# Two moves in a two-layer attention and expert kernel: the order of maxima among the key tiles of layer 2, and the last load of expert rows on SyncE's queue

## The chip, the core and the metric

The kernel runs on one core of a Trainium2 chip. The metric is the device time of one execution in microseconds. Before the change, three runs took 955.63, 950.43 and 952.44 us; their median is 952.44. One more execution was taken by the hardware profiler.

## What is computed

The input is an image of 32 x 32 positions with 384 channels, that is N = 1024 tokens. Three parts follow one another, each added to the tokens:

```python
x = x + _L0_conv_ref(_gn(x), ...)        # attention, 12 heads of 32, with biases for row and column distance
t = t + _L1_attn_ref(_ln_t(t), ...)      # attention, 12 heads of 32, no bias: "layer 2" here
t = t + _L1_ffn_ref(_ln_t(t), ...)       # 8 experts, each token goes to the best 2
```

```python
scores = jnp.einsum('bhqd,bhkd->bhqk', q, k) / d ** 0.5
attn = jax.nn.softmax(scores, axis=-1)
out = jnp.einsum('bhqk,bhkd->bhqd', attn, v)
...
h = jax.nn.relu(xr @ w1[e].T + b1[e])
y = h @ w2[e].T + b2[e]
out = out + tok_w[:, e:e + 1] * y
```

The softmax is over the 1024 keys of a query. Everything is float32; where a product is made of float32r parts, they are high and low halves.

## The kernel before

The program writes a stream of instructions for each engine by hand, with semaphores between them; nothing is scheduled by a tool. The index `L` is 0 for the first attention and 1 for the second, which the texts call layer 2.

**Attention, one head.** The softmax needs each query's maximum before the exponentials. Scores are laid out with keys on the partitions and 1024 queries along the free side. There are eight key tiles (`TT` = 8). For each of them PE makes `scores` (L744 to L755, two matmuls of 512 columns in layer 2, one for each half of the queries, into one of two pairs of banks), ScalarE the exponentials (`prob`, L1294, a ring of six tiles, `NP`), and PE the products with the values (`out_product`, with the columns of the array split in four, L762). Two key tiles make a pair, and the outputs of a pair come in the next one, so that the exponentials have time. For tiles from the sixth on (`s > adds`) PE also sums the probabilities by a product with ones; POOL adds up the first five tiles (L611, L615), and `sums` brings that in. The last two tiles of a head are multiplied with the values in the first pair of the next head.

**The maxima.** They are taken one or two heads ahead. `max_scores` (L734 to L742) makes for a tile of 128 queries an approximate score against all 1024 keys in two matmuls, one for each half of the keys; its weights are queries `qm[b][0:kr, qt:N:TT]`, read with a stride of eight. VectorE reduces each half (L1058). A matmul may overwrite a bank once VectorE has reduced what was there: `MAX_BANK = (0, 1, 0, 1, 2, 0, 1, 0, 2, 1, 0, 1, 2, 0, 1, 2)` gives the bank of each of a head's sixteen halves, `MAX_BACK` how many halves back the last user of the same bank lies, and L740 waits for it. The list `MAXIMA` says which tile of queries follows which key tile: the key tiles 0 to 7 are followed by the query tiles 5, 6, 7 of the next head and 0 to 4 of the head after it. When a head's sixteen halves are reduced, VectorE takes the maximum of both (`mcol`, L1062), and SyncE writes the row out and reads it back as row 96 of `qa` (`load_row`), on which the head's first score waits. VectorE's reciprocals (L1068, four parts) stand behind the maxima of the key tiles 3, 5, 6 and 7.

**The function `head`** (L781 to L795) is PE's order. For every pair it has: a score tile, the maxima that belong to it, the second score tile, its maxima, and then the outputs of the pair before. It is the same in both layers.

**The experts.** The tokens are sorted by expert in DRAM (`xs`), and every expert works on chunks of up to 320 rows. In this execution each of the eight experts has one chunk. A chunk has twelve steps of the first layer (L935), and the second layer (L947, L952) runs four steps behind. In the last step PE also turns the rows of the *next* chunk (`turn`, L925); after the last chunk, these are rows of zeros that nobody uses, but the turn is made all the same. SyncE loads the rows (`load_x`, L560) as soon as the turn before is done. ScalarE stores the outputs of a chunk during steps 8 to 11 of the next chunk (`STORE_AT`), and those of the last chunk at the end (L1398, L1400).

**The end.** Each token adds two rows of expert outputs. POOL gathers the first of each from `low`, once SyncE signals `low_all`, and the second from `ys` after `y_all`; eight gathers each (L696). VectorE adds them to the tokens (L1246), and SyncE stores the result (L593). `low_all` may be given when expert 6's last rows are stored, that is in steps 8 to 11 of expert 7's first chunk. SyncE's loop over the experts has this at its end, behind all other work for expert 6 and ahead of expert 7's loop:

```python
                if e == NE - 2:

                    sp.wait_ge(y_st, end * 64 + 128)
                    sp.sem_inc(low_all, 1)
```

Of the kernel before, what the change touches and what calls it, by code (L numbers as in the profile page):

```python
# [24 lines left out]
NE = 8  # L25
# [61 lines left out]
def build_program(nc, a):  # L87

    ctx = ExitStack()
    with ctx:  # L90
# [112 lines left out]
        h = put("h", [P, H_RING, 2 * WIDE], F32R)  # L203
# [118 lines left out]
        y_st = sem("y_st")  # L322
        low_all = sem("low_all")
# [73 lines left out]
        def _(sp):  # L397
# [29 lines left out]
            for L in L2:  # L427
# [92 lines left out]
                with sp.Fori(0, (NH - 4) // 4) as q:  # L520
                    for n in range(4):
                        h = q * 4 + n + 1
# [34 lines left out]
            def load_x(n, row):  # L557

                sp.wait_ge(x_mm, n * SUBS + SUBS)
                sp.dma_start(xs[:], xs_dram[bass.ds(row, SUBS * P), :].rearrange("(s p) c -> p s c", p=P)).then_inc(x_ld, 16)  # L560
# [4 lines left out]
            for e in range(NE):  # L565
                b = e % 2
                begin = sp.value_load(table_i[0:1, BEGIN + e:BEGIN + e + 1], min_val=e, max_val=CHUNKS - 1)
                end = sp.value_load(table_i[0:1, BEGIN + e + 1:BEGIN + e + 2], min_val=e + 1, max_val=CHUNKS)
                with sp.Fori(begin, end) as n:
                    row = sp.value_load(table_i[0:1, bass.ds(n + (START + 1), 1)], min_val=0, max_val=2 * N)  # L570
                    load_x(sp.snap(n + 1), row)
                if e + 2 < NE:

                    sp.wait_ge(s_mm, end * HC + WC)
                    load_second(sp, e + 2, b, 0)
                    sp.wait_ge(s_mm, end * HC + 2 * WC)
                    load_second(sp, e + 2, b, 1)
                    sp.wait_ge(f_mm, end * HC + HC)
                    for q in range(WQ):
                        load_first(sp, e + 2, b, q)  # L580
                    sp.wait_ge(s_mm, end * HC + HC)
                    load_second(sp, e + 2, b, 2)
                    sp.wait_ge(y_free, end + 1)
                    load_biases(sp, e + 2, b)
                if e == NE - 2:

                    sp.wait_ge(y_st, end * 64 + 128)
                    sp.sem_inc(low_all, 1)
            sp.wait_ge(y_st, end * 64 + 128)
            sp.sem_inc(y_all, 1)  # L590
            for tt in range(TT):
# [110 lines left out]
        def _(pe):  # L702
# [12 lines left out]
            for L in L2:  # L715
# [18 lines left out]
                def max_scores(h, b, qt):  # L734

                    if qt == 0:
                        pe.wait_ge(ld_m[L][b], (h - b) * 8 * n_m + 16 * n_m + 16 * (1 - L))
                    for half in range(2):
                        i = 2 * qt + half
                        wait(pe, mx_ok[L], 2 * TT * h + i - MAX_BACK[i] + 1)  # L740
                        mm(ps[:, MAX_BANK[i], :], qm[b][0:kr, qt:N:TT],  # L741
                           km[b][0:kr, half * HALF:(half + 1) * HALF], start=True, stop=True).then_inc(sm_ok[L], 1)  # L742

                def scores(h, b, s):  # L744
                    if s == 0:
                        pe.wait_ge(ld_a[L][b], (h - b) * 8 * n_a + 16 * n_a)
                        pe.wait_ge(ld_row[b], 8 * (h - b) + 8 * L * NH + 16)
                    wait(pe, p_ok[L], TT * h + s - 1)
                    for half in range(2):
                        out = ps[:, 3 + 2 * (s % 2) + half, :]  # L750
                        cols = slice(half * HALF, (half + 1) * HALF)
                        last = mm(out, ka[b][0:97, s * P:(s + 1) * P], qa[b][0:97, cols], start=True, stop=(L == 1))  # L752
                        if L == 0:
                            last = mm(out, eb[:, s * P:(s + 1) * P], qb[b][:, cols], start=False, stop=True)  # L754
                    last.then_inc(st_ok[L], 1)  # L755
# [21 lines left out]
                def sums(h, b, adds):  # L777
                    pe.wait_ge(a_ok[L], ADDS[L] * h + adds)
                    quarters(1, ones[:, 0:HD], acc[b], False, True).then_inc(s_ok[L], 1)

                def head(h, b, first=False, left=2):  # L781
                    adds = ADDS[L] if left else ADDS_LAST
                    for pair in range(TT // 2):
                        for s in (2 * pair, 2 * pair + 1):
                            scores(h, b, s)
                            for later, qt in (MAXIMA_FIRST if first else MAXIMA)[s]:
                                if left >= later:
                                    max_scores(h + later, b if later == 2 else 1 - b, qt)
                        if pair > 0:
                            for s in (2 * pair - 2, 2 * pair - 1):  # L790
                                out_product(h, b, s, adds)
                        elif not first:
                            for s in (TT - 2, TT - 1):
                                out_product(h - 1, 1 - b, s, ADDS[L])
                            sums(h - 1, 1 - b, ADDS[L])  # L795

                def first_maxima(maxima):
                    for h, m in maxima:
# [653 lines left out]
```

## Time and profile before

| | before |
|---|---|
| median of three runs | 952.44 us (950.43 to 955.63) |
| profiled execution, device time | 947.58 us |
| its span | 945.7 us |
| PE busy | 874.0 us (92%) |
| VectorE busy | 573.6 us (61%) |
| POOL busy | 475.1 us (50%) |
| ScalarE busy | 388.6 us (41%) |
| mean granted TensorE clock | 0.974 |

The span runs from the first to the last instruction of the program on the core; the device time has 1.9 us around it. Times within the profile count from the start of the span. Layer 1's attention lies between about 90 and 320 us, that of layer 2 between 388 and 564, and the experts start at 637.
### The profile page before, as it was taken

The page shows a single profiled execution, that of the slowest core. Times are in us where ns is not written, and L with a number is a line of the kernel's source. Part 1 is how long each engine was busy: PE and PEld are TensorE (multiplying, and loading weights), DVE is VectorE, ACT ScalarE, POOL GpSimd, SP SyncE. Part 2 cuts the span into 40 slices and gives each one's busy share as a digit, 9 for nine tenths or more (in the row PEclk, how much of TensorE's full clock was granted, in tenths as well). Part 3 has the DMA queues.
Part 4 walks back from the last instruction along what each step waited for, and adds up shares of the span by engine and source line. Part 5 has one row for each costly group of instructions (what it writes and reads, how often), then busy time and mean ns, then how long its engine had stood idle before and what let it go on. Part 6 is the DMA issues. An engine that isn't in the chain of part 4 may idle for free. (4 is left out here: it accounts for less than half of the span.)

```text
span 945.7 us, 17499 instructions
## 1 busy us (share of the span) xinstructions
PE 874.0 (92%) x5629; PEld 666.7 (70%) x5629; DVE 573.6 (61%) x1071; ACT 388.6 (41%) x621; POOL 475.1 (50%) x383
## 2 busy tenths in 40 slices
PE   4998999999999899999999998989999999999960
PEld 3565667777775445666666645649999999999950
DVE  5336666767761625778778725626678667766214
ACT  0221345445455222455646561305446446545310
POOL 0000467767769220367667667184646656652033
PEclk9999999999999999999999998898999999999975
DMA  9249354435422030223334215731745654572035
GB/s 316 71 159 279 119 161 116 126 99 139 106 76 60 6 71 19 57 66 74 88 67 92 59 38 206 251 133 48 255 130 201 223 197 151 205 253 66 17 118 154
DMA packets 63065, 119.93 MB, mean 127 GB/s; under 512 B 13688, under 2 KB 46968, under 8 KB 62992
## 3 DMA queue, kind: packets, MB, share of 16 engines
q1 hardware_dynamic: 54416, 104.24, 36.6%
q10 hardware_dynamic: 6528, 8.49, 2.8%
q0 software_dynamic: 2048, 6.29, 2.1%
q8 instruction: 38, 0.62, 0.3%
q14 instruction: 35, 0.29, 0.1%
HBM read 66.82 MB, written 22.81 MB: 95 GB/s over the span
## 5 line engine op out<-in xcount | busy, mean ns | idle before, releaser
L1058 DVE TENSOR_REDUCE mhalf<-ps 128x1 f32<-128x512 f32 x384 | 243.8, 681 | 96.4 <-PE ps L741 92.6
L1294 ACT ACTIVATE prob<-ps 128x1024 f32<-128x1024 f32 x192 | 190.4, 1026 | 201.1 <-PE ps L762 97.2
L615 POOL TENSOR_TENSOR qf<-qf,prob 128x1024 f32<-128x1024 f32 x79 | 188.3, 2384 | 16.2 <-POOL qf L615 8.2
L741 PE MATMUL ps<-km,qm 96*128 96x512 f32 x384 | 144.0, 452 | 7.2 <-DVE mhalf L1058 6.0
L752 PE MATMUL ps<-qa,ka 97*128 97x512 f32 x384 | 145.9, 423 | 1.6 <-issue 1.3
L741 PEld LDWEIGHTS ps<-km,qm 96*128 96x128 f32 x384 | 112.9, 321 | 30.3 <-DVE mhalf L1058 13.2
L947 PE MATMUL ps<-w_hi,h 128*128 128x384 f32 x384 | 115.3, 341 | 0.6 <-DVE h L1214 0.6
L762 PE MATMUL ps<-prob,va 128*32 128x256 f32 x1536 | 107.5, 385 | 0.0
L676 POOL TENSOR_TENSOR w_lo<-w_raw,w_hi 128x384 fp32r<-128x384 f32 x96 | 104.5, 1117 | 0.0
L672 POOL CAST w_hi<-w_raw 128x384 fp32r<-128x384 f32 x96 | 51.4, 575 | 102.2 <-DMA w_raw<-in_w 102.2
L752 PEld LDWEIGHTS ps<-qa,ka 97*128 97x128 f32 x384 | 69.1, 190 | 47.2 <-ACT prob L1294 27.1
L611 POOL TENSOR_TENSOR qf<-prob 128x1024 f32<-128x1024 f32 x24 | 57.3, 2389 | 77.9 <-ACT prob L1294 77.9
L935 PE MATMUL ps<-xT_hi,w_hi 128*128 128x320 f32 x288 | 89.7, 311 | 1.0 <-DVE xT_lo L1202 1.0
L935 PE MATMUL ps<-xT_hi,w_lo 128*128 128x320 f32 x288 | 89.6, 311 | 0.0
L634 POOL COPY va<-vf 128x256 f32 (+1 forms) x24 | 9.5, 396 | 159.2 <-DVE vf L1041 103.6
L935 PE MATMUL ps<-xT_lo,w_hi 128*128 128x320 f32 x288 | 89.3, 310 | 0.0
L1365 ACT ACTIVATE h_f<-ps,b1c 128x320 f32<-128x320 f32 x96 | 50.7, 528 | 88.4 <-PE ps L935 81.1
L1212 DVE TENSOR_TENSOR h<-h_f,h 128x64 fp32r<-128x64 f32 x96 | 40.7, 424 | 59.8 <-ACT h L1367 59.2
L754 PE MATMUL ps<-qb,eb 128*128 128x512 f32 x192 | 76.4, 398 | 0.0
L1068 DVE RECIPROCAL rec<-vsb 128x64 f32<-128x64 f32 x96 | 49.8, 534 | 39.3 <-ACT vsb L1302 39.3
L947 PEld LDWEIGHTS ps<-w_hi,h 128*128 128x128 f32 x384 | 71.6, 189 | 0.9 <-issue 0.9
L762 PEld LDWEIGHTS ps<-prob,va 128*32 128x32 f32 x1536 | 40.4, 109 | 41.2 <-issue 21.9
(152 smaller groups left out, 1341.0 us busy)
## 6 DMA issues: line engine op xcount, KB each, us to landing
w_raw<-in_w SPq DMA_DIRECT2D x48, 768.0 KB, 7.2
qa<-parts SPq DMA_DIRECT2D x72, 128.0 KB, 2.4
ka<-parts SPq DMA_DIRECT2D x72, 128.0 KB, 2.4
qb<-heads SPq DMA_DIRECT2D x12, 512.0 KB, 3.6
xs<-xs SPq DMA_DIRECT2D x9, 576.0 KB, 4.7
heads<-r_hi SPq DMA_DIRECT2D x6, 512.0 KB, 4.6
heads<-r_lo SPq DMA_DIRECT2D x6, 512.0 KB, 4.9
qm<-parts SPq DMA_DIRECT2D x24, 128.0 KB, 2.3
```

The lines of the kernel that those rows point to most:

```text
L611: pool.tensor_tensor(acc[b], prob[:, 0, :], prob[:, 1, :], ALU.add).then_inc(a_ok[L], 1)
L615: pool.tensor_tensor(acc[b], acc[b], prob[:, n % NP, :], ALU.add).then_inc(a_ok[L], 1)
L672: pool.tensor_copy(w2_hi[b][:, c, :], w2_raw[b][:, c, :]).then_inc(w2_hi_ok[b], 1)
L676: pool.tensor_tensor(w2_lo[b][:, c, :], w2_raw[b][:, c, :], f(w2_hi[b][:, c, :]), ALU.subtract).then_inc(w2_ok[b], 1)
L741: mm(ps[:, MAX_BANK[i], :], qm[b][0:kr, qt:N:TT], km[b][0:kr, half * HALF:(half + 1) * HALF], start=True, stop=True).then_inc(sm_ok[L], 1)
L752: last = mm(out, ka[b][0:97, s * P:(s + 1) * P], qa[b][0:97, cols], start=True, stop=(L == 1))
L754: last = mm(out, eb[:, s * P:(s + 1) * P], qb[b][:, cols], start=False, stop=True)
L762: last = mm(ps[HD * r:HD * (r + 1), OUT_BANK, half * QUARTER:(half + 1) * QUARTER], lhs, src[:, r * QUARTER:(r + 1) * QUARTER], start=star ...
L935: last = mm(ps[:, c % BANKS, 0:width], w[:, k, c * P:(c + 1) * P], x[:, k, 0:width], start=(k == 0 and n == 0), stop=(k == KT - 1 and n == 2))
L947: last = mm(ps[:, 4 + sub, 0:C], part(c, rows), w[:, c, :], start=(c == 0 and n == 0), stop=(c == HC - 1 and n == 2))
L1058: v.tensor_reduce(mhalf[:, b, qt, half:half + 1], ps[:, MAX_BANK[i], :], AX.X, ALU.max).then_inc(mx_ok[L], 1)
L1294: act.activation(prob[:, s % NP, :], ps[:, 3 + 2 * (s % 2):5 + 2 * (s % 2), :].rearrange("p a b -> p (a b)"), ACT.Exp).then_inc(p_ok[L], 1)
```

## The change

It has two parts, and neither adds nor removes work.

First, in layer 2 alone, `head` has for each pair of key tiles: both scores, the two maxima of the first tile, the outputs of the pair before (in a head's first pair the last outputs and sums of the head before), and then the two maxima of the second tile. Layer 1 keeps its order.

Second, SyncE's wait for expert 6's stores and its signal `low_all` move from the end of the loop's turn for expert 6 into the turn for expert 7, behind the loads of rows that follow expert 7's chunks. The number it waits for is the same, since expert 7 begins with the chunk at which expert 6 ends.

```diff
--- before.py
+++ after.py
@@ -569,6 +569,10 @@
                 with sp.Fori(begin, end) as n:
                     row = sp.value_load(table_i[0:1, bass.ds(n + (START + 1), 1)], min_val=0, max_val=2 * N)
                     load_x(sp.snap(n + 1), row)
+                if e == NE - 1:
+
+                    sp.wait_ge(y_st, begin * 64 + 128)
+                    sp.sem_inc(low_all, 1)
                 if e + 2 < NE:
 
                     sp.wait_ge(s_mm, end * HC + WC)
@@ -582,10 +586,6 @@
                     load_second(sp, e + 2, b, 2)
                     sp.wait_ge(y_free, end + 1)
                     load_biases(sp, e + 2, b)
-                if e == NE - 2:
-
-                    sp.wait_ge(y_st, end * 64 + 128)
-                    sp.sem_inc(low_all, 1)
             sp.wait_ge(y_st, end * 64 + 128)
             sp.sem_inc(y_all, 1)
             for tt in range(TT):
@@ -781,11 +781,16 @@
                 def head(h, b, first=False, left=2):
                     adds = ADDS[L] if left else ADDS_LAST
                     for pair in range(TT // 2):
-                        for s in (2 * pair, 2 * pair + 1):
-                            scores(h, b, s)
+                        def maxima(s):
                             for later, qt in (MAXIMA_FIRST if first else MAXIMA)[s]:
                                 if left >= later:
                                     max_scores(h + later, b if later == 2 else 1 - b, qt)
+
+                        scores(h, b, 2 * pair)
+                        if L == 0:
+                            maxima(2 * pair)
+                        scores(h, b, 2 * pair + 1)
+                        maxima(2 * pair + 1 - L)
                         if pair > 0:
                             for s in (2 * pair - 2, 2 * pair - 1):
                                 out_product(h, b, s, adds)
@@ -793,6 +798,8 @@
                             for s in (TT - 2, TT - 1):
                                 out_product(h - 1, 1 - b, s, ADDS[L])
                             sums(h - 1, 1 - b, ADDS[L])
+                        if L == 1:
+                            maxima(2 * pair + 1)
 
                 def first_maxima(maxima):
                     for h, m in maxima:
```

## Rows read from the trace of the kernel before

**Rows 1.** Chain of waits, last two expert chunks: start us, us, what

```profile
868.65 1.31 PE ps L935 x9
869.96 0.98 PE ps L925 x9
...
877.53 0.35 PE ps L952 x2
...
902.25 1.33 PE ps L935 x9
```

**Rows 2.** Timeline of PE, last chunk: start us, us, engine, line, operation [idle <-releaser]

```profile
912.87 2.18 PE L925 MATMUL ps<-ident,xs 128*128 128x128 f32 x9 [9.31 <-DMA xs<-xs]
...
922.35 0.34 PE L952 MATMUL ps<-w_lo,h 128*128 128x384 f32 x1
```

**Rows 3.** Timeline of SyncE, POOL and ScalarE, end of the run

```profile
906.09 0.99 POOL L696 DMA_INDIRECT gy<-low,where_i  x1 [48.11 <-SPq L588]
...
908.33 0.41 SPq L560 DMA_DIRECT2D xs<-xs  x1
...
925.42 0.40 ACTq L1398 DMA_DIRECT2D ys<-ysb  x1
...
929.53 0.94 POOL L696 DMA_INDIRECT gy<-ys,where_i  x1 [13.68 <-SPq L590]
```

**Rows 4.** Stretch after the wait: busy PE, PEld, DVE, ACT, POOL; PEclk, DMA, GB/s

```profile
912.70:922.70 10.00, 9.82 (x49) 9.50 (x49) 1.40 (x3) 1.31 (x3) 2.54 (x3) 0.81 0.30 83
```

**Rows 5.** Timeline of PE, one pair of key tiles in layer 2

```profile
436.36 0.74 PE L752 MATMUL ps<-qa,ka 97*128 97x512 f32 x2
436.93 0.65 PE L741 MATMUL ps<-km,qm 96*128 96x512 f32 x2
437.42 0.63 PE L752 MATMUL ps<-qa,ka 97*128 97x512 f32 x2
437.88 0.87 PE L741 MATMUL ps<-km,qm 96*128 96x512 f32 x2
438.68 1.07 PE L762 MATMUL ps<-prob,va 128*32 128x256 f32 x16
439.68 0.74 PE L752 MATMUL ps<-qa,ka 97*128 97x512 f32 x2
```

**Rows 6.** Timeline of PE, end of a pair in layer 1

```profile
256.96 0.64 PE L741 MATMUL ps<-km,qm 96*128 96x512 f32 x2
257.53 1.07 PE L762 MATMUL ps<-prob,va 128*32 128x256 f32 x16
```

**Rows 7.** Timeline of PE's weight loads, the same pair of layer 2

```profile
436.35 0.30 PEld L752 LDWEIGHTS ps<-qa,ka 97*128 97x128 f32 x2 [0.41 <-ACT prob L1294]
...
438.12 0.31 PEld L741 LDWEIGHTS ps<-km,qm 96*128 96x128 f32 x1 [0.15 <-DVE mhalf L1058]
```

**Rows 8.** Timeline of VectorE, the same pair of layer 2

```profile
437.38 1.29 DVE L1058 TENSOR_REDUCE mhalf<-ps 128x1 f32<-128x512 f32 x2 [2.13 <-PE ps L741]
```

**Rows 9.** Page, costliest groups: busy us, mean ns of one | idle before, releaser

```profile
L1058 DVE TENSOR_REDUCE mhalf<-ps 128x1 f32<-128x512 f32 x384 | 243.8, 681 | 96.4 <-PE ps L741 92.6
```

**Rows 10.** DMA issues from 902 to 920: KB each, median us to landing

```profile
gy<-low,where_i POOLq DMA_INDIRECT x8, 3.9
```

**Rows 11.** Timeline of PE, head 0 of layer 2: its first score, its first outputs

```profile
388.71 0.74 PE L752 MATMUL ps<-qa,ka 97*128 97x512 f32 x2
...
393.63 1.07 PE L762 MATMUL ps<-prob,va 128*32 128x256 f32 x16
```

**Rows 12.** Timelines of PE, POOL and SyncE, from one head's first score to the next's

```profile
446.75 0.74 PE L752 MATMUL ps<-qa,ka 97*128 97x512 f32 x2
...
448.17 0.74 POOL L624 TENSOR_TENSOR osb<-vsb,rec 128x256 f32<-128x256 f32 x1
...
458.98 0.24 SPq L474 DMA_DIRECT2D qa<-row  x1
...
461.75 0.74 PE L752 MATMUL ps<-qa,ka 97*128 97x512 f32 x2
```

## The prediction

> **What bounds the kernel now.** I read the chain of waits first, for the end of the run, because one half of the change is there. The next-to-last chunk of the experts runs its last first-layer group at 868.65 and its second layer ends at 877.88, 9.23 us later. The last chunk does the same from 902.25 and its second layer ends at 922.69, 20.44 us later [rows 1, 2]. The row of PE in between says why: the turn of the next rows waited 9.31 us for the DMA that fills `xs`. SyncE issued that DMA at 908.33 [rows 3], although `xs` had been free since the turn at 870 [rows 1]: SyncE stood at its wait for the stores of expert 6's outputs, which lies ahead in its queue and ended shortly before POOL's first gather at 906.09. After the wait PE works for 10 us at a granted clock of 0.81 [rows 4], a mixture of 1.2 and 2.4 GHz. So the last chunk loses 11.21 us, 9.31 of it the wait and about 1.9 the slow start.
>
> Then I read PE's timeline in layer 2, where the other half lies. A pair of key tiles takes 3.32 us there: two scores 0.57, two maxima 0.49, two scores 0.46, two maxima 0.80, two outputs 1.00 until the next pair's first score [rows 5] (I call the four maxima M0a, M0b, M1a, M1b). In layer 1, whose pair ends in the same way, the last two maxima take only 0.57 until the outputs [rows 6]. The 0.23 us between is a wait: M1b's weight load starts at 438.12, idle until VectorE's reduction [rows 7], because M1b writes the bank that M0a wrote three maxima ago. M0a starts at 436.93, VectorE at 437.38, 0.45 later [rows 5, 8]; its reduction takes 0.68 [rows 9], and M1b's load follows 0.05 after that. PE is else dense, and VectorE sat idle 2.13 us before this pair [rows 8]: it is a latency from PE to VectorE and back that PE waits for, not VectorE's rate.
>
> **The change, part by part.**
>
> *The end.* The load of the rows after the last chunk goes ahead of SyncE's wait in its queue. Its own wait is for the turn at 870, so it lands some 30 us before PE wants it, as in every earlier chunk. It adds no instruction. What it is moved past is one wait and one signal; behind these in SyncE's queue there is nothing before the outputs' signal, and POOL's gathers of the low rows still start when expert 7's chunk has stored expert 6's last rows, at 906.09. PE's last chunk should then run like the one before it: 902.25 + 9.23 = 911.48 instead of 922.69, that is 11.21 us. What could be late next is POOL, which gathers the low rows until 13.68 us before 929.53, that is 915.85 [rows 3]. The stores of the last outputs start at 925.42 and the second gathers at 929.53; less 11.2 these are 914.2 and 918.3, and POOL has been free for 2.4 us by then, so the gain reaches the end. VectorE adds the first eight gathered tiles in between, which has room: a gathered tile lands some 3.9 us after its issue [rows 10], so the first of the second gathers is there at about 922.
>
> The stores will now overlap the last low gathers. A store that were as slow as a gather would land about 1.8 us later than now, and one that isn't slowed costs nothing. A third bound is below nothing, 0.4, if VectorE also starts closer behind PE. I take 0.3, since most gathers have landed by 914: the end gains 10.9, between 9.4 and 11.6. The Trainium skill (DMA: Bandwidth & Descriptors, section Issuing engines are not separate DMA queues) says that transfers started by the scalar, sync and gpsimd engines run on the same 16 DMA engines and interleave; no row shows these two kinds together, and by it the end would gain nearer to 9.4.
>
> *Layer 2.* The new order of a pair is S0, S1, M0a, M0b, outputs, M1a, M1b. Nothing is added or removed on any engine; scores, maxima and outputs keep their durations except where a weight load can't hide behind the matmul before it. After the outputs no load hides: the first score after them takes 0.10 longer than the second (0.57 against 0.47). M1a would now stand there, and its weights are read with a stride: such a load takes 0.31 [rows 7] against 0.19 for a score's (0.30 for two that overlap). What a bare load of a maximum costs is seen at M1b: from its load at 438.12 to the outputs at 438.68 is 0.56 [rows 5, 7], and in layer 1 the same step, with the load hidden, is 0.57 - 0.24 = 0.33. So 0.23 instead of 0.10.
>
> Without any wait the new pair would be: M1a and M1b 0.49 + 0.23 = 0.72, two scores 0.47, two scores 0.47, M0 to outputs 0.57, outputs 1.00: 3.23 us, 0.09 to 0.10 less than now.
>
> But a new wait comes. M0b writes the bank of the previous pair's M1b in three of the four pairs of a head (list `MAX_BANK`: indices 11, 3 and 7 go back two places; 15 goes back three, to M1a). In the old order the outputs and the scores stood between these two; in the new one only the scores and M0a do. Counted from M1a's load: M1a starts at 0.23, VectorE 0.45 later at 0.68, the two reductions end 1.29 after that [rows 8] at 1.97, M0b's load starts 0.05 later at 2.02, the outputs 0.56 after it at 2.58, the next M1a 1.00 later at 3.58. Without the wait the outputs would start at 2.23. So such a pair costs 3.57 to 3.58 instead of 3.32, I take +0.25; the fourth gains 0.10. A head: 3 x 0.25 - 0.10 = +0.65 us. M1b no longer waits, since M0a's reduction has the outputs to hide in.
>
> Heads 1 to 9 are whole: 5.85. Head 0 has two such pairs, +0.50, and head 10 one, +0.25. Head 0's start gets shorter, because its first outputs come after three pairs of maxima instead of four: now 388.71 to 393.63, 4.92 us [rows 11]; in the new order 0.57 + 0.47 for four scores, 1.19 from M0a to M1b's load (0.45 + 0.69 + 0.05), 0.47 for M1b, 0.47 + 0.47 for four scores, 0.57 for M0: 4.21, so -0.70. In head 11 the POOL adds decide as before; the fourth reciprocal of a head now comes after the last outputs, POOL's multiplication some 0.8 us later, and with it the last row of maxima: up to 0.8, I take 0.1. Layer 2: 5.85 + 0.50 + 0.25 - 0.70 + 0.1 = +6.0 us.
>
> The bounds of layer 2: if M1a's bare load costs 0.10 like a score's, the waiting pair is 3.45 and the other 3.10: 9 x (0.39 - 0.22) + 0.26 + 0.13 - 0.70 = +1.2; with the full 0.8 at the end it is +6.7.
>
> **Sum.** -10.9 + 6.0 = -4.9 us. The profiled execution took 947.58 (its span is 945.7), which would become 942.7. The median of the three runs is 952.44, 4.9 above the profiled one; on it I forecast 952.44 - 4.9 = 947.5. From the bounds, -11.6 + 1.2 = -10.4 and -9.4 + 6.7 = -2.7: 942.0 to 949.7.
>
> **Rivals.**
> (a) *The bank wait in layer 2 doesn't show*, for instance since PE does not get to M0b before VectorE is done. For it: PE has 1.65 us of work between M1a's load and the point at which M0b's load could start, against 2.02 of latency, so that 0.37 less of latency would do. Against it: the same latency shows today in M1b, with the same 0.23 in every pair that I looked at. Then each of the 36 pairs of heads 1 to 9 gains 0.10, head 0 some 0.9: -4.5, with the end -15.4: 937.0.
> (b) *The maxima's load hides behind the outputs.* Against it: the score's load after the outputs starts only when they are through, after 0.41 of idle [rows 7]. Then a waiting pair would cost 0.07 less than now and the fourth 0.41 less, 9 x 0.62 + 0.9 = -6.5, with the end -17.4: 935.0. The Trainium skill (TensorE: Matmul & The Clock Gate, section Step-by-step: what each phase is for) states it as a rule that PE's queue pulls weight loads ahead of matmuls in flight, unless row groups conflict; the rows here speak for a conflict.
> (c) *The row of maxima becomes the bound: slower.* Each head's first score needs the row that SyncE writes out and reads back, issued after POOL's multiplication, four stores and six loads: multiplication at 448.17, last issue at 458.98, first score at 461.75, in a head of 15.0 us [rows 12]. That leaves 2.8 us for the landing; I reckon with half of it, an estimate, so 1.4 are to spare; the later multiplication takes 0.4 of it and the longer head gives 0.6. If this queue takes 2.8 us more than in this profile, 1.2 us a head are missing after these 1.6, in ten heads 12: -10.9 + 6.0 + 12 = +7, 959.5. It decides from a delay of 1.6 us on, and over no change from 2.1.
> (d) *The last load is still late*, because something else holds SyncE. Nothing in its queue speaks for it. Only layer 2's cost is left: 952.44 + 6.0 = 958.4.
>
> **How the numbers follow.** Forecast 0.80, (a) 0.10, (b) 0.03, (c) 0.05, (d) 0.02. Within 0.5%, about what a measurement of this kernel can tell from no change, means 947.68 to 957.2, so the forecast stands on that bound. I give 0.43 of its 0.80 to faster, since the low bound lies further away than the high one, and 0.37 to the same. With (a) and (b): faster 0.56, same 0.37, slower 0.07. The range takes the bounds, 942.0 to 949.7, widened by 1.5 above for the spread of the runs (950.43 to 955.63).
>
> **What would show it.** In the profile after: the turn in the last chunk without a wait and PE's clock whole until 911 plus what layer 2 has added; POOL idle 2 to 3 us ahead of its second gathers instead of 13.7; in layer 2, weight loads of the second M0 matmul with idle time that VectorE ends, in three pairs of four, and pairs of 3.57, 3.57, 3.22 us without the column sums, where they are all 3.32 now. If the pairs are at 3.2, (a) holds; if M1a's load starts before the outputs are through, (b); if the first score of a head waits, (c). The forecast is wrong above all if the bare load costs another amount, since each 0.1 us of it is worth some 4 us.

## The result, and the profile after

Over nine runs of each kernel on the same chip the changed kernel takes 944.65 us (943.89 to 947.86), the kernel before 950.43 (947.21 to 955.63). The ratio is 0.9946, with a 95% interval of 0.9922 to 0.9971: the change makes the kernel faster by about half a per cent. The forecast was 947.5 with a range of 942.0 to 951.2.

| | before | after |
|---|---|---|
| profiled execution, device time | 947.58 us | 943.94 us |
| its span | 945.7 us | 942.0 us |
| PE busy | 874.0 us (92%) | 878.1 us (93%) |
| VectorE busy | 573.6 us (61%) | 575.3 us (61%) |
| POOL busy | 475.1 us (50%) | 478.8 us (51%) |
| mean granted TensorE clock | 0.974 | 0.978 |

The stages say more than these shares. I cut each span at instructions that both kernels have. Layer 2 runs from the first score of its head 0 to the first matmul of the projection behind it, and the end runs from the last first-layer group of the last chunk to the end of the span:

| stage | before | after | difference | forecast |
|---|---|---|---|---|
| up to layer 2's first score | 388.71 | 391.28 | +2.57 | 0 |
| layer 2 | 175.09 | 181.20 | +6.11 | +6.0 |
| projection, experts up to the last chunk's last first-layer group | 338.45 | 335.73 | -2.72 | 0 |
| end | 43.43 | 33.83 | -9.60 | -10.9 |

So both parts did in the main what was forecast: layer 2 within 0.1 us, though by terms that offset each other, as shown further down, the end 1.3 short. The two other stages cancel in this pair of profiles, and I come back to them under experiment 1.

**The end.** Chain of waits of the kernel after (start us, us, what):

```profile
908.21 1.33 PE ps L942 x9
...
919.71 4.30 POOL gy L696
```

Timeline of PE in the last chunk, after: the turn, which no idle time precedes, and the last matmul of the second layer.

```profile
909.36 1.15 PE L932 MATMUL ps<-ident,xs 128*128 128x128 f32 x9
...
917.11 0.34 PE L959 MATMUL ps<-w_lo,h 128*128 128x384 f32 x1
```

In [rows 2] the turn waited 9.31 us and took 2.18; now it waits for nothing and takes 1.15. PE ends at 917.45, 9.24 us after its last first-layer group, where the next-to-last chunk took 9.23. So PE has gained 11.20 us, clock included, where 11.21 was forecast. But the chain names something that was not in the forecast: a single gather of POOL that takes 4.30 us. POOL's timeline, after: the first low gather, then the sixth, the seventh, the eighth and the first of the second gathers (the second to fifth are like the sixth).

```profile
912.13 1.00 POOL L696 DMA_INDIRECT gy<-low,where_i  x1 [48.10 <-SPq L575]
...
918.46 0.95 POOL L696 DMA_INDIRECT gy<-low,where_i  x1 [0.30 <-issue]
919.71 4.30 POOL L696 DMA_INDIRECT gy<-low,where_i  x1 [0.30 <-issue]
924.32 0.95 POOL L696 DMA_INDIRECT gy<-low,where_i  x1 [0.31 <-issue]
925.58 0.95 POOL L696 DMA_INDIRECT gy<-ys,where_i  x1 [0.30 <-issue]
```

The seventh gather takes 4.30 us, the others 0.95 to 1.00. POOL gets to the second gathers only at 925.58, without having waited for their signal. VectorE, in the same microseconds, has one run of six adds without a gap:

```profile
919.94 3.25 DVE L1253 SCALAR_TENSOR_TENSOR t<-gy,wts,t 128x384 f32<-128x384 f32 x6
```

**Layer 2.** Timeline of PE, after, the pair without a bank wait and one with it:

```profile
440.15 0.87 PE L741 MATMUL ps<-km,qm 96*128 96x512 f32 x2
440.86 1.09 PE L752 MATMUL ps<-qa,ka 97*128 97x512 f32 x4
441.79 0.65 PE L741 MATMUL ps<-km,qm 96*128 96x512 f32 x2
442.37 1.07 PE L762 MATMUL ps<-prob,va 128*32 128x256 f32 x16
443.37 0.87 PE L741 MATMUL ps<-km,qm 96*128 96x512 f32 x2
444.08 1.08 PE L752 MATMUL ps<-qa,ka 97*128 97x512 f32 x4
445.00 1.01 PE L741 MATMUL ps<-km,qm 96*128 96x512 f32 x2
445.93 1.07 PE L762 MATMUL ps<-prob,va 128*32 128x256 f32 x16
446.93 0.87 PE L741 MATMUL ps<-km,qm 96*128 96x512 f32 x2
```

The first pair takes 443.37 - 440.15 = 3.22 us, the second 446.93 - 443.37 = 3.56; each took 3.32 in [rows 5]. They differ in the first tile's maxima (441.79 and 445.00): 0.58 until the outputs in the one, 0.93 in the other. The weight loads of the second pair say why:

```profile
443.37 0.56 PEld L741 LDWEIGHTS ps<-km,qm 96*128 96x128 f32 x2 [0.41 <-DVE mhalf L1065]
443.84 0.89 PEld L752 LDWEIGHTS ps<-qa,ka 97*128 97x128 f32 x4
...
445.38 0.31 PEld L741 LDWEIGHTS ps<-km,qm 96*128 96x128 f32 x1 [0.28 <-DVE mhalf L1065]
```

The load of M0b at 445.38 stood behind 0.28 us of idle time, which VectorE's reduction ended. Layer 2 has thirty such rows, three in each of heads 1 to 9, two in head 0 and one in head 10, as counted in the forecast; one more load of a maximum waits for VectorE at head 0's start. The 0.41 ahead of M1a's load at 443.37 is the same idle time that a score's load had there in [rows 7]: the releaser named had long been done, and PE was busy with the outputs.

### The profile page after: what moved, and what is told of

Its sections match the earlier page's. It is cut to its first block, busy times and chain, and to the rows that moved or that the text cites. A ratio compares the mean times of both kernels' runs of the same rounds, so it can differ in the third digit from the quotient of the medians.

```text
span 942.0 us, 17499 instructions
## 1 busy us (share of the span) xinstructions
PE 878.1 (93%) x5629; PEld 666.6 (71%) x5629; DVE 575.3 (61%) x1071; ACT 389.1 (41%) x621; POOL 478.8 (51%) x383
## 4 chain that ended last, share of the span: by engine, by line
PE 57%; POOL 5%; DVE 4%; issue 2%; DMA 1%; ACT 1%; POOLq 0%; DVEq 0%; SPq 0%; ACTq 0%
PE ps L942 14%; PE ps L954 10%; PE ps L762 8%; PE ps L741 7%; PE ps L752 5%; PE ps L959 3%; PE ps L725 3%; PE ps L870 2%; POOL gy L696 2%; POOL xs L686 2%; PE ps L823 1%; POOL qf L615 1%; PE ps L932 1%; DVE stat L1119 1%; DVE t L1117 1%
## 5 line engine op out<-in xcount | busy, mean ns | idle before, releaser
L741 PE MATMUL ps<-km,qm 96*128 96x512 f32 x384 | 154.9, 470 | 7.5 <-DVE mhalf L1065 6.3
L752 PE MATMUL ps<-qa,ka 97*128 97x512 f32 x384 | 134.3, 410 | 2.2 <-issue 1.7
L752 PEld LDWEIGHTS ps<-qa,ka 97*128 97x128 f32 x384 | 72.4, 190 | 35.4 <-ACT prob L1301 19.4
L1219 DVE TENSOR_TENSOR h<-h_f,h 128x64 fp32r<-128x64 f32 x96 | 44.4, 462 | 58.3 <-ACT h L1374 57.7
```

The lines of the kernel that those rows point to most:

```text
L741: mm(ps[:, MAX_BANK[i], :], qm[b][0:kr, qt:N:TT], km[b][0:kr, half * HALF:(half + 1) * HALF], start=True, stop=True).then_inc(sm_ok[L], 1)
```

## The experiments

Each kernel is the changed one with the edit shown. The theory: the end gains by the load's place in SyncE's queue, layer 2 loses by two things that belong to the new order (a strided weight load that nothing hides, and the bank list made for the old order), and POOL's late second gathers come from VectorE's adds.

**1 and 2: each part alone.** The first has the new order and SyncE's old queue, the second the moved wait and the old order.

```diff
 # 1: SyncE
-                if e == NE - 1:
-                    sp.wait_ge(y_st, begin * 64 + 128)
-                    sp.sem_inc(low_all, 1)
...
+                if e == NE - 2:
+                    sp.wait_ge(y_st, end * 64 + 128)
+                    sp.sem_inc(low_all, 1)
```

```diff
 # 2: head
-                        scores(h, b, 2 * pair)
...
+                        for s in (2 * pair, 2 * pair + 1):
+                            scores(h, b, s)
...
```

> The kernel before with the new order in layer 2 alone; SyncE's signal stays where it was. The theory: the second maximum of a pair's first tile (M0b) now waits for VectorE's reduction of the last maximum of the pair before (M1b), 0.35 us in three pairs of four, and the maximum behind the outputs loads its weights in the open (0.23 instead of 0.10). Layer 2, from head 0's first score to the first projection, gets 6.0 us longer (5 to 7): pairs without sums of 3.56, 3.57 and 3.22 us, a head of 15.65 instead of 15.01. The end keeps its 9.3 us wait for the last rows. So +6 us against the kernel before. A rival, that the order by itself does nothing or gains and that the changed kernel paid elsewhere: 0 to -4 us.

> The kernel before with SyncE's signal behind the last load of rows alone; layer 2 keeps its old order. The theory: the last chunk loses its wait of 9.3 us and runs at the full clock (11.2 us less until PE's end), of which 1.3 to 1.6 are given back because one of POOL's gathers is held up by VectorE's adds: the stretch from the last chunk's last first-layer group to the end is 33.8 us as in the changed kernel, 43.4 before. So -9.6 us (-9 to -11.2). A rival, that the two parts help each other (the end only gained since layer 2 shifted something): less than -8.

The order alone: 956.58 us, ratio 1.0073 (1.0047 to 1.0100). The queue alone: 941.05 us, ratio 0.9915 (0.9883 to 0.9947). Both stand against a median of 948.42 for the kernel before on the same chip. By stages, with those of the following experiments:

| kernel | layer 2 | end |
|---|---|---|
| before | 175.09 | 43.43 |
| after | 181.20 | 33.83 |
| 1, order only | 181.72 | 44.0 |
| 2, queue only | 175.05 | 33.65 |
| 3, other banks | 172.52 | 33.51 |
| 4, adds with gaps | 181.66 | 34.75 |
| 5, contiguous weights | 172.38 | 33.79 |
| 6, early stores | 181.58 | 32.44 |
| 7, old order, other banks | 185.09 | 33.59 |
| 8, other banks and early stores | 171.41 | 32.15 |

Each part acts in its own stage only. The medians do not add up: +8.2 and -7.4 us give +0.8, where the whole change gave -5.8, and the runs of the kernel before alone spread over 7.7 us on that chip. So the parts are told by their stages. With the order alone the turn waits as before (timeline of PE, kernel 1):

```profile
920.20 2.18 PE L932 MATMUL ps<-ident,xs 128*128 128x128 f32 x9 [9.24 <-DMA xs<-xs]
```

With the queue alone a pair in layer 2 takes 3.32 us, and POOL's seventh gather is slow here too (timelines of PE and of POOL, kernel 2):

```profile
439.88 0.74 PE L752 MATMUL ps<-qa,ka 97*128 97x512 f32 x2
...
443.20 0.74 PE L752 MATMUL ps<-qa,ka 97*128 97x512 f32 x2
```

```profile
913.58 4.41 POOL L696 DMA_INDIRECT gy<-low,where_i  x1 [0.30 <-issue]
...
919.54 0.95 POOL L696 DMA_INDIRECT gy<-ys,where_i  x1 [0.30 <-issue]
```

So the slow gather belongs to the earlier end, not to layer 2.

The other stages of the table above are not the change's. Layer 1's first score, ahead of everything that was touched, comes at 103.93 before, 106.46 after, 104.28 and 104.05 in kernels 1 and 2. The projection behind layer 2 takes 26.60 before, 23.66 after, and 26.93 and 26.48 here. The window view shows the same seven microseconds of it before and after (stretch, length, busy PE, PEld, VectorE, ScalarE, POOL with instructions; granted clock, DMA share, GB/s):

```profile
575.00:582.00 7.00, 4.18 (x15) 2.75 (x15) 5.65 (x14) 1.64 (x5) 7.00 (x10) 0.75 1.02 403
```

```profile
583.70:590.70 7.00, 4.18 (x20) 2.51 (x19) 5.73 (x15) 1.64 (x5) 7.00 (x10) 1.00 1.00 397
```

The granted clock is 0.75 in the one, between the levels of 1.2 and 2.4 GHz, and 1.00 in the other, with the same code in that stretch. In both, PE had run only eight matmuls in the six microseconds before its work became dense again, at 579.12 and 587.91. Kernels 4 and 6 have the code of the changed kernel up to there, and in their profiles the projection takes 26.27 and 26.75: the granted clock differs from execution to execution, and what decides it was not tried. So a single pair of profiles (3.6 us apart) need not agree with the medians (5.8 apart).

**3: a bank list for the new order.** In layer 2 the sixteen halves use the three banks in another sequence, so that no half reuses a bank while its reduction can still be running.

```diff
-MAX_BANK = (0, 1, 0, 1, 2, 0, 1, 0, 2, 1, 0, 1, 2, 0, 1, 2)
+MAX_BANK = ((0, 1, 0, 1, 2, 0, 1, 0, 2, 1, 0, 1, 2, 0, 1, 2),
+            (1, 2, 0, 1, 0, 2, 1, 0, 1, 2, 0, 1, 0, 2, 1, 0))
...
-                        wait(pe, mx_ok[L], 2 * TT * h + i - MAX_BACK[i] + 1)
+                        wait(pe, mx_ok[L], 2 * TT * h + i - MAX_BACK[L][i] + 1)
```

> The changed kernel with other banks for layer 2's maxima (layer 1 keeps its own): in the order of a pair they are 0, 1, 0, 2 and then 1, 0, 1, 2, so that M0b writes the bank of the M1a before, and only M1b's bank is reused after a whole pair; M1a writes M0a's or M0b's, with the outputs between. Nothing else changes. The theory: M0b's wait is gone, all pairs without sums take 3.22 us, a head 14.6 instead of 15.65; some 30 pairs by 0.35 are 10.5 us less than the changed kernel, that is 14 to 16 less than before. The rival, that the new order is slow because both scores of a pair stand back to back and the exponentials hold the second one up, expects the changed kernel's time and its pairs of 3.57. A third case: the row of maxima on SyncE's queue, with 0.5 us to spare by my count, becomes the bound; then heads are 14.7 to 15.0 and the first score of each head waits, and 4 to 8 us of the 10.5 are seen.

933.73 us, ratio 0.9824 (0.9790 to 0.9858): 10.9 us under the changed kernel's median, which was taken beside other runs of the kernel before (median 950.43, here 948.42). Timeline of PE, kernel 3, starts of four pairs in a row and of the next head's first:

```profile
448.80 0.87 PE L742 MATMUL ps<-km,qm 96*128 96x512 f32 x2
...
452.00 0.87 PE L742 MATMUL ps<-km,qm 96*128 96x512 f32 x2
...
455.21 0.87 PE L742 MATMUL ps<-km,qm 96*128 96x512 f32 x2
...
463.36 0.87 PE L742 MATMUL ps<-km,qm 96*128 96x512 f32 x2
```

Every pair now takes 3.20 to 3.21, and M0b's wait is gone. A head takes 463.36 - 448.80 = 14.56 instead of 15.63. Layer 2 is 8.7 us shorter than after, though, not the 10.5 expected. The rest stands in head 11, whose first score waits for its row of maxima, and whose next outputs then run at a low clock (timeline of PE, and the window view as above):

```profile
545.82 1.16 PE L753 MATMUL ps<-qa,ka 97*128 97x512 f32 x4 [1.53 <-issue]
```

```profile
547.30:550.90 3.60, 3.60 (x41) 1.49 (x29) 0.00 (x0) 1.75 (x2) 1.30 (x2) 0.53 0.07 18
```

The wait was 0.71 before and 0.90 after, and 1.26 to 1.34 in kernels 1, 4, 5 and 6, whose order is the changed kernel's. So the row of maxima is late by then, in one head of twelve. The granted clock of 0.53 is close to the level of 1.2 GHz, and head 11 takes 15.03 us where it took 13.85. In kernel 8, whose layer 2 has the same code, PE had waited 1.62 us at this place, the clock behind it was 1.00, and head 11 took 13.84. There layer 2 is 9.8 us shorter than after. So 1.2 us of the 1.8 that are missing here go with the clock of this execution, and 0.6 with the wait.

**4: gaps between the adds.** If VectorE's unbroken run of adds holds up the gather, waiting for each add to be done before the next is issued should give POOL its turn.

```diff
+                    if r == 0:
+                        v.wait_ge(t_out, tt + 1)
```

> The changed kernel in which VectorE, after each of its first eight adds at the end, waits for that add's own completion, so that its adds no longer follow each other without a gap. The theory: POOL's seventh gather took 4.30 us instead of 0.95 in the changed kernel since VectorE's six adds (3.25 us) stood against it without a gap; with gaps it takes 0.95 to 2, POOL's second gathers start right after SyncE's signal (0.3 to 1.3 us earlier), and the end is 1 us shorter (0.3 to 1.3). The rival, that the gather was held up by the stores of the last outputs, issued just then on the same DMA engines, expects 4.3 us again and no gain.

948.01 us, ratio 0.9979 (0.9959 to 0.9999): no gain over the changed kernel, whose interval of 0.9922 to 0.9971 overlaps with this one, so that the times show no loss either. The view of POOL (kernel 4, seventh and eighth low gather, first of the second ones):

```profile
922.81 1.75 POOL L696 DMA_INDIRECT gy<-low,where_i  x1 [0.30 <-issue]
924.86 1.00 POOL L696 DMA_INDIRECT gy<-low,where_i  x1 [0.30 <-issue]
...
929.25 1.06 POOL L696 DMA_INDIRECT gy<-ys,where_i  x1 [3.39 <-SPq L590]
```

The seventh gather drops from 4.30 to 1.75, so it was the unbroken run of adds that held it; the stores, which are issued beside it here too, did not. But the second gathers then wait 3.39 us for SyncE's signal, which comes when the last outputs are stored. Those stores are now slower: DMA issues at the end (KB each, median us from issue to landing), kernel 4 and then the kernel after:

```profile
ys<-ysb ACTq DMA_DIRECT2D x2, 192.0 KB, 2.4
ys<-ysb ACTq DMA_DIRECT2D x2, 48.0 KB, 3.4
```

```profile
ys<-ysb ACTq DMA_DIRECT2D x2, 192.0 KB, 2.1
ys<-ysb ACTq DMA_DIRECT2D x2, 48.0 KB, 1.9
```

In the changed kernel the held gather ended at 924.01, and its rows landed 2.07 us later; by then all four stores had landed, the last at 923.97. Here the rows of the seventh and eighth gathers move beside the last small stores, and these land in 3.4 instead of 1.9. The end is 34.75 instead of 33.83. Of the 0.92 us between, 0.48 is the later start of the second gathers; 0.44 lies behind it, and for that I have no cause. That the gathers' rows slow the stores is argued from this one profile: in the changed kernel the sixth gather's rows, which landed at 921.52, moved beside the first two stores, and these landed in 2.1 and 1.9 all the same. The expected gain did not come.

**5: contiguous weights.** The maxima in layer 2 take 128 queries side by side instead of every eighth.

```diff
-                        mm(ps[:, MAX_BANK[i], :], qm[b][0:kr, qt:N:TT],
+                        mm(ps[:, MAX_BANK[i], :], qm[b][0:kr, qt:N:TT] if L == 0 else qm[b][0:kr, qt * P:(qt + 1) * P],
```

> The changed kernel in which the maxima of layer 2 read 128 queries that lie next to each other as their weights, instead of every eighth; a query's row then holds the maximum of another query, which changes the exponentials' scale and not what is timed. It measures the bare load by itself. The theory: what M1a costs behind the outputs is the length of its weight load that nothing hides, 0.23 us with a stride and 0.10 without. All pairs get 0.13 shorter, 3.43 and 3.10 without sums, and layer 2, 181.2 us in the changed kernel, gets some 5 us shorter (4 to 5.5); the 0.35 that M0b waits stays. The rival, that the 0.23 are the switch of the array from four column groups to one and not the load: 181 again.

Layer 2 takes 172.38, that is 8.8 less than after, and the one run 934.71 us. Timeline of PE, kernel 5: the start of a pair without the bank wait and its scores, the start of one with it and that pair's first maxima and outputs; behind it the weight loads of M0a and M0b in the second pair.

```profile
449.25 0.72 PE L741 MATMUL ps<-km,qm 96*128 96x512 f32 x2
449.82 1.09 PE L752 MATMUL ps<-qa,ka 97*128 97x512 f32 x4
...
452.30 0.73 PE L741 MATMUL ps<-km,qm 96*128 96x512 f32 x2
...
453.81 0.87 PE L741 MATMUL ps<-km,qm 96*128 96x512 f32 x2
454.61 1.07 PE L762 MATMUL ps<-prob,va 128*32 128x256 f32 x16
455.61 0.73 PE L741 MATMUL ps<-km,qm 96*128 96x512 f32 x2
```

```profile
453.58 0.19 PEld L741 LDWEIGHTS ps<-km,qm 96*128 96x128 f32 x1
454.17 0.19 PEld L741 LDWEIGHTS ps<-km,qm 96*128 96x128 f32 x1 [0.41 <-DVE mhalf L1065]
```

The first takes 3.05 (3.22 after), the second 3.31 (3.56). From M1a to the scores it is 0.57 instead of 0.71. M0 to the outputs takes 0.80 in the second instead of 0.93. A load takes 0.19 instead of 0.31. The reading of columns with a stride is thus what the bare load costs beyond the 0.10 of a score's, as the forecast had it, and not the switch of PE's columns after the outputs. The expectation was too small, 4 to 5.5 us, because I had counted one load in a waiting pair. There are two: M1a's after the outputs, and M0b's own, which can't run ahead either while it waits for its bank. Twice 0.13 is the 0.25 that the pair got shorter.

**6: earlier stores.** In the last expert, expert 6's outputs are stored in steps 4 to 7, so that the low gathers are over before VectorE's adds begin.

```diff
-                    if c in STORE_AT:
-                        if c == STORE_AT[0]:
+                    at = STORE_AT if e < NE - 1 else (4, 5, 6, 7)
+                    if c in at:
+                        if c == at[0]:
```

> The changed kernel in which the last expert's chunk stores the outputs of expert 6 in its steps 4 to 7 instead of 8 to 11. The theory: the low gathers then start 10.9 us earlier and are through before VectorE's adds and before the last stores; none takes over 1.1 us, the stores land in 1.9 to 2.2 us, and the second gathers start at SyncE's signal, 21.7 us after the last chunk's last first-layer group (23.0 in the changed kernel): the end is 1.2 us shorter (0.8 to 1.5). The rival, that the second gathers are bound by something else and start as late as before: no gain at the end.

The end takes 32.44, 1.39 less than after; the one run 943.37 us. The 21.7 and 23.0 us of the expectation are counted from the third-last first-layer group, although it says the last; so counted, 21.67 was measured here and 22.98 after. From the last group it is 16.06 and 17.37. Timeline of POOL, kernel 6, the first and the last low gather and the first of the second ones, and of VectorE:

```profile
901.97 0.99 POOL L696 DMA_INDIRECT gy<-low,where_i  x1 [37.20 <-SPq L575]
...
910.80 0.94 POOL L696 DMA_INDIRECT gy<-low,where_i  x1 [0.30 <-issue]
...
925.10 0.94 POOL L696 DMA_INDIRECT gy<-ys,where_i  x1 [13.35 <-SPq L590]
```

```profile
920.77 4.31 DVE L1253 SCALAR_TENSOR_TENSOR t<-gy,wts,t 128x384 f32<-128x384 f32 x8
```

No gather is slow, POOL waits 13.35 us as it did before the change [rows 3], and VectorE's eight adds run with no gather beside them.

**7: the old order with experiment 3's list.** This tells whether that list is better as such.

```diff
-                        scores(h, b, 2 * pair)
...
+                        for s in (2 * pair, 2 * pair + 1):
+                            scores(h, b, s)
...
+            (1, 2, 0, 1, 0, 2, 1, 0, 1, 2, 0, 1, 0, 2, 1, 0))
```

> The new bank list in the old order of layer 2 (SyncE's queue as in the changed kernel). The theory: the list belongs to the order. M1a now writes M0a's bank, two maxima back, and in the old order only two scores stand between: M0a to the load of M1a 1.19 us instead of 0.70, then M1a's bare load and M1b, 1.99 from M0a to the outputs where the old list has 1.75. All pairs 3.56 us without sums, layer 2 some 9 us longer than 175.1 (7 to 10). The rival, that the new list is better in any order: 175 or less.

Layer 2 takes 185.09, 10.0 more than before; the one run 945.91 us. A pair takes 444.79 - 441.22 = 3.57 (timeline of PE, kernel 7):

```profile
441.22 0.74 PE L753 MATMUL ps<-qa,ka 97*128 97x512 f32 x2
...
444.79 0.74 PE L753 MATMUL ps<-qa,ka 97*128 97x512 f32 x2
```

A list of banks is good or bad for one order: experiment 3's gains 8.7 us in the new one (9.8 in kernel 8) and loses 10.0 in the old one.

**8: 3 and 6 together.**

> Changed kernel, with the new bank list for layer 2 and the last expert's early stores. The theory: both gains add, layer 2 takes 172.5 us as with the list alone, the end 38.0 as with the early stores alone, together 12.5 to 13 us less than the changed kernel: a ratio to the kernel before of 0.979 to 0.983. The rival, that head 11's wait for its row or the second gathers take the gain back: the time with the bank list alone, 0.982 to 0.984.

930.74 us, ratio 0.9816 (0.9776 to 0.9857), against 948.26 for the kernel before on that chip: faster than both kernels. The 38.0 us of the expectation are again counted from the third-last group. The interval holds both the expectation's ratio and its rival's, so that the medians do not decide between them. Against experiment 3 its interval overlaps, so that the early stores' part of it rests on the end of the profile (32.15 against 33.51), not on the medians. In kernels 7 and 8 the stage ahead of layer 2, from layer 1's projection to the first score of head 0, takes 77.4 instead of 79.6 us; why was not followed up.

## Why the prediction was right, and where it was wrong

**What bounds the kernel.** Right at both places: experiment 2 removes the wait at the end and nothing else, and its end is 9.8 us shorter; the 0.23 us wait in every pair of layer 2 was a matter of banks, since in the same order another list, and nothing else in layer 2, makes the pair 3.57 (7); in the new order the list makes M0b's wait go (3).

**Layer 2, the bare load.** Right in its size, 0.23 against 0.10 for a score's: 0.71 measured from M1a to the scores where 0.72 was forecast, and experiment 5 takes 0.14 off that step (0.13 by the forecast). Rival (b) falls with the 0.41 us of idle ahead of all forty loads that follow outputs. The Trainium skill (TensorE: Matmul & The Clock Gate, section Step-by-step: what each phase is for) has PE pull weight loads ahead of matmuls in flight where the row groups don't conflict or the load goes to the background buffer. The trace agrees with the rule between scores and maxima (the scores' load at 443.84 starts 0.24 ahead of their matmul, while a maximum's matmul runs), and shows no load of a maximum pulled ahead of these outputs. That a conflict of rows is the reason, as the forecast read it, is not shown: the scores use 97 rows and the maxima 96, and there the loads run ahead all the same.

**Layer 2, the bank wait.** Right in place and count, and nearly in size: thirty waits, in three pairs of four, pairs of 3.56 and 3.22 us, and a head of 15.63 us, 0.02 under the forecast. Rival (a) falls. Experiment 3 shows the world of rival (a), no bank wait, and there layer 2 is indeed shorter than before, by 2.6 us; rival (a) put this at 4.5, 0.9 of it in head 0, which took 12.98 us there and 13.00 before.

**Head 0 and head 11.** Here the forecast missed a step: it took head 0's shorter front for a gain. The front does take 4.19 us (391.28 to 395.47), where 4.21 was forecast and 4.92 stood before [rows 11]. But the fourth pair of maxima, which no longer stands ahead of the first outputs, has not gone: it now stands behind the head's last outputs, ahead of head 1's first score (timeline of PE, after).

```profile
404.03 0.87 PE L741 MATMUL ps<-km,qm 96*128 96x512 f32 x2
404.74 1.08 PE L752 MATMUL ps<-qa,ka 97*128 97x512 f32 x4
```

So its 0.71 us are paid there. In all, from first score to first score:

| heads | forecast | measured |
|---|---|---|
| 0 | -0.20 | +0.46 |
| 1 to 9 | +5.85 | +5.61 |
| 10 | +0.25 | +0.29 |
| 11 | +0.1 | -0.25 |
| layer 2 | +6.0 | +6.11 |

In head 11 PE had waited 0.50 us for POOL's adds ahead of its sums, and waits no longer; the forecast had this stay as before. That layer 2 came within 0.1 us is thus luck in part: 0.66 too little in head 0 against 0.24 and 0.35 too much in the others. Rival (c) did not come: only head 11 waits for its row, 0.90 us instead of 0.71.

**The end, PE.** Right: 11.20 us, with the turn's wait gone and a granted clock of 1.00 in the last chunk's end (908.20 to 917.45). Rival (d) falls.

**The end, POOL.** This is the step that failed: "POOL has been free for 2.4 us by then, so the gain reaches the end", and with it the 2 to 3 us of idle time that the profile was to show ahead of the second gathers. POOL had no idle time there at all. The forecast had moved the stores and the adds forward but left POOL's gathers with the durations that they had where no add ran beside them, and had given VectorE's adds "room" only as a matter of VectorE's own time. In the new place the adds run beside the seventh gather and hold it for 3.35 us, so that POOL comes to the second gathers 1.31 us after the point at which the signal alone would have let it start (17.37 and 16.06 us from the last first-layer group, experiment 6). That 16.06 is the 27.28 of before (929.53 - 902.25) less 11.22: the forecast's path without the slow gather. The same hold shows in each of the kernels 2, 3, 5 and 7 (4.33 to 4.41 us). What remains, 0.3 us, is that the part behind the second gathers' start takes 16.46 instead of 16.15 us; over all the profiles it takes 16.08 to 16.9, and I have no cause for it.

**The end, stores.** The 0.3 us for slower stores was put down to the wrong contention. In the changed kernel the stores land in 1.9 to 2.1 us, as before, and the held gather's rows move only when they have landed; in experiment 4, without that hold, the last small ones took 3.4. The gain of 9.60 lies within 9.4 to 11.6, but for another reason than the one that set that bound: that it came close to 9.4 is luck. The Trainium skill (DMA: Bandwidth & Descriptors, section Issuing engines are not separate DMA queues) has transfers of the scalar, sync and gpsimd engines interleave on the same DMA engines, and the forecast had the end gain nearer to 9.4 by it. The trace agrees in kernel 4, with the 3.4 us; in the changed kernel the gain fell short through POOL's gather and not through the stores.

**The sum.** -9.60 + 6.11 = -3.5 us in the two stages that were changed, where -4.9 was forecast, while the medians moved by 5.8. The absolute forecast of 947.5 started from a median of three runs, 952.44; that of nine is 950.43. Some 2 of the 2.85 us by which it is too high are this, not the mechanism. The median lies in the range, but with the misses above: 1.3 us at POOL's gather and 0.7 in head 0.

## What to carry to other kernels

When the order of work on one engine changes, walk the list of its shared banks again: here the same three banks in another sequence were worth 8.7 us in layer 2 (9.8 in kernel 8), more than the reordering alone lost. Work that moves from the front of a head to its end is not saved; add up whole heads, not fronts. A stage that moves earlier meets other neighbours: ask for each engine on the path what the other engines do beside it in the new place, since a duration from the old place holds only for the old neighbours. And before mending one contention on the path, look at what it keeps apart: the gather that was held up seems also to have given the last stores a clear way.

## What the runs showed of the hardware

**An unbroken run of adds on VectorE holds up an indirect gather that POOL issues.** A gather that takes 0.95 us alone took 4.30 and 4.41 us (after, kernel 2) beside an unbroken run of adds with two inputs in SBUF, and 1.75 beside adds with gaps. The gather ended at 919.71 + 4.30 = 924.01, 0.8 us after the last of the adds (919.94 + 3.25 = 923.19), as if it had stood still until then. A single add does not do this: in kernel 6 one lies wholly beside a gather that takes 0.94 us (timelines of POOL and VectorE).

```profile
932.60 0.94 POOL L696 DMA_INDIRECT gy<-ys,where_i  x1 [0.30 <-issue]
932.64 0.62 DVE L1253 SCALAR_TENSOR_TENSOR t<-gy,wts,t 128x384 f32<-128x384 f32 x1 [1.45 <-DMA gy<-ys,where_i]
```

The Trainium skill (SBUF — State Buffer, section Who interferes with whom) has a VectorE instruction with two inputs in SBUF contend with a GpSimd instruction that reads SBUF; the trace agrees for the unbroken run, since each add reads two tiles there and POOL reads the gather's indices there, and shows no such wait for the single add. Whether it is these reads that stood still, no run here shows.

**A weight load with a stride costs where nothing hides it.** Every eighth column of a float32 tile loads in 0.31 us, columns side by side in 0.19 (experiment 5). After the outputs, or behind a bank wait, the difference is paid, and in layer 2 that came to 8.8 us. No load of a maximum was pulled ahead of the outputs: all forty in the changed kernel have 0.41 us of idle time ahead of them.
